# An audio tower in one launch: ringed projections, single-chain gates, weights loaded during layer norms, merged causal weights, three-pass recurrent inputs

### What does this kernel compute?

```python
# 0 token conv over 5 frames, relu, batch norm -> (4, 746, 128)
# 1 relative attention: qkv = group_norm(x @ W_qkv), 8 heads, relative embedding,
#   softmax, output group_norm(out) * scale + bias
# 2 mixture: conv router, 10 experts, top 2, shared conv expert
# 3 dense attention, one head                    softmax(q k^T * scale) x
# 4 pooled mixture, gates once for each batch:
#     a = softmax(x @ attn_w + attn_b, over positions); pooled = sum(a * x)
#     gates = softmax(pooled @ gate_w + gate_b); top 2, renormalised
# 5 dense attention, low rank
# 6 recurrent experts: router top 2 of 8; an LSTM over the 4 batches as steps
#     gates = xt @ Wi + h @ Wh + b
#     c = sigmoid(f) * c + sigmoid(i) * tanh(g); h = sigmoid(o) * tanh(c); y = h @ Wo + bo
# 7 causal attention, 16 heads of 32: y = x @ Wl[h] + bl[h]; q, k, v = y @ Wq[h], ...
#     out = softmax(causal(q k^T)) v; out @ Wo^T + bo
# 8 mixture: 8 experts, top 2, layer norms
```

### What does the change do?

A stage can list what it wants loaded early (`AHEAD`); the layer norm before it issues these loads. Stages 1 to 7 use it. The last layer norm stores the output chunk by chunk.

```diff
-def layer_norm(nc, K, name, src="hT", affine_d=None, add=False):
+def layer_norm(nc, K, name, src="hT", affine_d=None, add=False, out=None, ahead=()):
...
         def _(sp):
+            for tile, source in ahead:
+                sp.dma_start(tile[:], source).then_inc(K["ahead_in"], 16)
...
+            if out is not None:
+                for c, (b, half) in enumerate(CHUNKS):
+                    sp.wait_ge(moved, c + 1)
+                    sp.dma_start(h_chunk(out, b, half), h_chunk(hT, b, half)).then_inc(stored, 16)
+                sp.wait_ge(stored, N * 16)
```

```diff
-            with pe.Fori(0, B) as b:
-                pe.wait_ge(norm_done, b * 2 + 2)
-                for j in range(2):
...
-                for j in range(2):
-                    gn[j].pe(nc, pe, b)
...
+            for i in range(2 * B + 2):
+                if i < 2 * B:
+                    project(i)
+                if 1 <= i <= 2 * B:
+                    groups(i - 1)
+                if i >= 3 and i % 2 == 1:
+                    turn((i - 3) // 2)
...
+            zero_at = [(name, slot, t) for name in ("rel_bias", "rel_probs") for slot in range(2) for t in range(SKEW_TILES)]
+            sp.wait_ge(filled, 5)
+            for b in range(B):
+                for name, slot, t in zero_at[b::B]:
+                    sp.dma_start(scratch[name][slot, t], zeros[:]).then_inc(zeroed, 16)
+                sp.wait_ge(split_done, b + 1)
                 for s in range(NPART):
                     for row, src in ((s, 0), (s + NPART, 1)):
-                        sp.dma_start(lhs_d[bass.ds(b * HEADS0, HEADS0), row * QD:row * QD + QD, :],
+                        sp.dma_start(lhs_d[b * HEADS0:(b + 1) * HEADS0, row * QD:row * QD + QD, :],
```

```diff
+            for dst, src in zip(caus, ("caus_wl", "caus_bl", "caus_wqkv", "caus_wo", "caus_bo")):
+                sp.dma_start(dst[:], io[src]).then_inc(caus_in, 16)
             turns(sp, body)
...
+            sp.wait_ge(m_copied, GROUPS + 2)
+            sp.dma_start(scratch["caus_merged"], merged[:]).then_inc(kept, 16)
...
+            for b in range(B):
+                moments(b)
...
+            nc.tensor.matmul(g_ps[:, 0:B].unsqueeze(2), gavg[:], mv[:, :, 0:1], start=True, stop=True).then_inc(g_mean, 1)
...
+            nc.tensor.matmul(g_ps[:, B:2 * B], gavg[:], spread[:], start=True, stop=True).then_inc(g_var, 1)
```

```diff
-                nc.tensor.matmul(s_ps[0:1, 0:BANK], aw[:], zT[:, z0:z0 + BANK], start=True, stop=True)
...
-                pe.wait_ge(row_ready, b + 1)
-                nc.tensor.matmul(b_ps[:, 0:BANK], ones[:], row[:, 0:BANK], start=True, stop=True)
...
+                nc.tensor.matmul(s_ps[b % S][:, 0:BANK], aw_all[:], zT[:, z0:z0 + BANK], start=True, stop=True)
...
+            for b in range(B):
+                mm = nc.tensor.matmul(g_ps[0:1, b * E1:(b + 1) * E1], pooled[:, b:b + 1], gw[:], start=True, stop=True)
```

```diff
-                    mm = nc.tensor.matmul(bank, w[e % 2][:, g * P:(g + 1) * P], z, start=True, stop=(s == 0))
+                    mm = three_passes(nc, g_ps[n % RING][:, 0:HALF + 1], [part[:, g * P:(g + 1) * P] for part in wi[e % 2]], z, True, s == 0)
...
+        @block.gpsimd
+        def _(pool):
+            for n, x in enumerate(masked):
...
+                for j in range(2):
+                    nc.gpsimd.tensor_tensor(xm[n % XM_BUFS][j][:], z_parts[j][:, z_cols(s, i)].bitcast(F32),
+                                            row_wide(e, k, s, i), ALU.mult).then_inc(xm_ready, 1)
...
-                nc.vector.tensor_tensor(xm[n % 4][:], zT[:, LEAD + s * LP + i * HALF:LEAD + s * LP + i * HALF + HALF],
-                                        row(e, k, s, i), ALU.mult).then_inc(xm_ready, 1)
+            def split_weights(e):
...
+            def split_z(s, i):
```

```diff
+        merged, wo, shift = K["ahead"]
...
+                    stack(sp, m, 0)
+                    if m > 0:
+                        stack(sp, m, 1)
...
+                if n == -2:
+                    stack(act, 0, 1)
...
-            pe.wait_ge(filled, 4)
+            pe.wait_ge(w_in, 48)
             for n in range(-2, TURNS3 + 1):
+                if n == -1:
+                    pe.wait_ge(filled, 4)
```

More of the change, by code:

```diff
@@ L225, in layer_norm @@
                                "scaled", "moved", "dve_copied", "act_copied"))
+        stored = a.sem("stored")
         block = ctx.enter_context(nc.Block())
@@ L372, in audio_tower @@
         K["second_back"] = a.sems("second_back", B)
+        ahead_in = a.sems("ahead_in", len(STAGES))
         load_constants(nc, io, K)
         for n in range(len(STAGES)):
[L375 to L384, removed]
+            with ExitStack() as ctx_n:
+                early = Alloc(nc, ctx_n, f"early{n}")
+                K["ahead"] = [early.sb(f"w{i}", shape) for i, (shape, _) in enumerate(AHEAD.get(n, ()))]
+                K["ahead_in"] = ahead_in[n]
+                if n > 0:
+                    sources = [source(io, scratch) for _, source in AHEAD.get(n, ())]
+                    layer_norm(nc, K, f"ln{n}", ahead=list(zip(K["ahead"], sources)))
+                STAGES[n](nc, io, K, scratch)
 STAGES[0] = lambda nc, io, K, scratch: token_conv(nc, io, K)
@@ L547, in _, with project @@
         def _(pe):
-            pe.wait_ge(w_in, 64)
-            with pe.Fori(0, B) as b:
-                pe.wait_ge(norm_done, b * 2 + 2)
-                for j in range(2):
[L552 to L555, removed]
-                for j in range(2):
-                    gn[j].pe(nc, pe, b)
[L558 to L562, removed]
+            def project(i):
+                b, j = i // 2, i % 2
+                if i >= RING and (i - RING) % 2 == 0:
+                    pe.wait_ge(norm_done, i - RING + 1)
+                elif i >= RING:
+                    pe.wait_ge(turn_used, (i - RING) // 2 + 1)
+                x = x_ps[i % RING]
+                nc.tensor.matmul(x[:, 0:BANK], w[:, j, :], zT[:, b * LP + LEAD:b * LP + LEAD + BANK], start=True, stop=True)
+                nc.tensor.matmul(x[:, BANK:L], w[:, j, :], zT[:, b * LP + LEAD + BANK:b * LP + LEAD + L],
+                                 start=True, stop=True).then_inc(proj_done, 1)
@@ new lines, in groups, with turn @@
+            def groups(i):
+                g = group_cols(i)
+                pe.wait_ge(mean_in, i + 1)
+                nc.tensor.matmul(g[:, 0:1], gavg[:], work[i % 2][:, 0:1], start=True, stop=True).then_inc(g_mean, 1)
+                pe.wait_ge(spread_in, i + 1)
+                nc.tensor.matmul(g[:, 1:2], gavg[:], work[i % 2][:, 3:4], start=True, stop=True).then_inc(g_var, 1)
+            def turn(b):
+                pe.wait_ge(norm_done, 2 * b + 2)
+                for t in range(TILES):
+                    mm = nc.tensor.transpose(turned_cols(b)[:, t * P:(t + 1) * P], v[b % 2][:, t * P:(t + 1) * P], K["ident"][:])
+                mm.then_inc(turned, 1)
@@ L584, in _ @@
+            act.wait_ge(filled, 5)
+            for i in range(2 * B + 3):
+                if i >= 3 and i % 2 == 1 and (i - 3) // 2 < B:
+                    keep((i - 3) // 2)
+                if i < 2 * B:
+                    apply(i)
+                if i >= 4 and i % 2 == 0 and (i - 4) // 2 < B:
+                    store((i - 4) // 2)
         @block.vector
         def _(dve):
-            dve.sem_inc(turn_used, 1)
-            dve.sem_inc(split_done, 1)
-            dve.sem_inc(stacked, 16)
+            for x in qk + v:
+                nc.vector.memset(x[:, L:LP], 0.0).then_inc(filled, 1)
@@ L589, in _, with relative @@
             nc.vector.memset(zeros[:], 0.0).then_inc(filled, 1)
-            nc.vector.memset(qk[:], 0.0).then_inc(filled, 1)
-            nc.vector.memset(v[:], 0.0).then_inc(filled, 1)
-            dve.wait_ge(rel_in, 48)
+            dve.wait_ge(filled, 5)
+            once_chain = Chain(dve, once)
+            c = Chain(dve, chain)
+            def relative():
+                dve.wait_ge(rel_in, 48)
+                once_chain.link(nc.vector.tensor_scalar(relc[:], rel16[:], rel16[:, REL:REL + 1], None, ALU.subtract))
+                split3(nc, once_chain, [relp[:, i, :] for i in range(3)], relc[:], rel16[:], rel_split)
+                for t in range(SKEW_TILES):
+                    once_chain.link(nc.vector.tensor_tensor(relv[:, t, :], relv[:, t, :], relv0[:], ALU.subtract))
@@ L593, in _, with last @@
+            def last(b):
+                nc.vector.tensor_copy(parts[b % 2][:, 2, :], rest[:]).then_inc(split_done, 1)
+                dve.wait_ge(split_done, b + 1)
             dve.wait_ge(w_in, 64)
-            c = Chain(dve, once)
-            c.link(nc.vector.tensor_scalar(relc[:], rel16[:], rel16[:, REL:REL + 1], None, ALU.subtract))
-            split3(nc, c, [relp[:, i, :] for i in range(3)], relc[:], rel16[:], rel_split)
             c.link(nc.vector.tensor_tensor(cols[:, 1, 1:2], cols[:, 1, 1:2], relv_col[:], ALU.add))
-            for t in range(SKEW_TILES):
```

(111 more changed lines are left out.)

544 lines of the change are left out of this document (294 added, 250 removed).

### Where does the old version spend its time?

The page is one execution under the profiler, slowest core; times in us unless marked ns, Lnnn a source line. Parts: engine busy times, 40 slices in busy tenths (PEclk is TensorE's granted clock), DMA queues, the critical chain, the costliest instruction groups (busy, mean ns, idle before and its releaser), DMA issues. The chain is left out here.

```text
span 3021.5 us, 48207 instructions
## 1 busy us (share of the span) xinstructions
PE 2502.7 (83%) x16218; PEld 1707.1 (56%) x16266; DVE 1700.7 (56%) x3666; ACT 1324.0 (44%) x2799; POOL 202.5 (7%) x240
## 2 busy tenths in 40 slices
PE   5379999966799978768959999997599999973992
PEld 3245555534788866534745666664466666643881
DVE  3478888853436334522535777775477677653223
ACT  2167777752134214434614555553155555532441
POOL 0000000000410410000000000000100000003233
PEclk8579999987899988879969999998699999986996
DMA  1456666632336300001012123220432332202671
GB/s 54 138 167 191 192 196 194 192 115 94 102 93 205 90 14 3 1 28 30 1 57 104 76 83 145 76 76 5 104 81 65 82 73 63 63 3 71 206 220 47
DMA packets 166566, 286.93 MB, mean 95 GB/s; under 512 B 44652, under 2 KB 125924, under 8 KB 162292
## 3 DMA queue, kind: packets, MB, share of 16 engines
q1 hardware_dynamic: 152900, 262.80, 28.6%
q0 software_dynamic: 6144, 12.60, 1.4%
q10 hardware_dynamic: 7360, 9.44, 1.1%
HBM read 167.71 MB, written 79.86 MB: 82 GB/s over the span
## 5 line engine op out<-in xcount | busy, mean ns | idle before, releaser
L2975 ACT ACTIVATE lstm_gate<-lstm_g_ps,lstm_bias 128x373 f32<-128x373 f32 x368 | 210.1, 573 | 251.6 <-PE lstm_g_ps L2936 238.1
L3574 DVE TENSOR_REDUCE caus_nmx<-caus_a_ps 128x4 f32<-128x512 f32 (+5 forms) x352 | 215.9, 642 | 106.2 <-PE caus_a_ps L3390 103.6
L2936 PE MATMUL lstm_g_ps<-lstm_state,lstm_w 128*128 128x373 f32 x640 | 255.5, 481 | 6.7 <-DVE lstm_state L3058 4.1
L3525 ACT ACTIVATE caus_probsT<-caus_s_ps 128x512 f32<-128x512 f32 (+4 forms) x352 | 189.9, 559 | 149.5 <-PE caus_s_ps L3409 145.9
L2930 PE MATMUL lstm_g_ps<-lstm_xm,lstm_w 128*128 128x373 f32 x512 | 203.4, 479 | 0.0
L3390 PE MATMUL caus_a_ps<-caus_ks,caus_qs 96*128 96x128 f32 (+6 forms) x768 | 180.4, 327 | 10.5 <-DVE caus_nmx L3574 10.4
L3409 PE MATMUL caus_s_ps<-caus_qs,caus_ks 98*128 98x128 f32 (+6 forms) x768 | 186.1, 333 | 1.4 <-DMA caus_qs<-caus_nmT 1.0
L959 DVE TENSOR_REDUCE rel_nmax<-rel_s_ps 128x1 f32<-128x746 f32 x192 | 178.8, 931 | 7.7 <-PE rel_s_ps L797 0.8
L812 PE MATMUL rel_t_ps<-tower_ident,rel_probs 128*128 128x128 f32 x1152 | 169.3, 285 | 14.5 <-DVE rel_probs L939 10.2
L915 ACT ACTIVATE rel_probs<-rel_s_ps,rel_nmax 128x746 f32<-128x746 f32 x192 | 172.2, 897 | 2.8 <-DVE rel_nmax L959 2.7
L2936 PEld LDWEIGHTS lstm_g_ps<-lstm_state,lstm_w 128*128 128x128 f32 x640 | 122.7, 192 | 87.6 <-DVE lstm_state L3058 4.7
(11 more groups left out here) (477 smaller groups left out, 4930.3 us busy)
## 6 DMA issues: line engine op xcount, KB each, us to landing
lstm_row<-gates SPq DMA_DIRECT2D x16, 1536.0 KB, 13.8
moe_w<-in_moe_w SPq DMA_DIRECT2D x38, 578.0 KB, 3.9
moe_ew<-in_moe_w SPq DMA_DIRECT2D x33, 578.0 KB, 3.7
caus_qs<-caus_xh SPq DMA_DIRECT2D x128, 93.2 KB, 2.1
caus_ks<-caus_xh SPq DMA_DIRECT2D x128, 93.2 KB, 2.1
lstm_row<-gates SPq DMA_DIRECT2D x8, 1152.0 KB, 7.4
moe_x<-moe_xs SPq DMA_DIRECT2D x71, 128.0 KB, 3.7
moe_ys<-moe_yo SPq DMA_DIRECT2D x71, 128.0 KB, 1.7
```

The source lines that it names most:

```text
L2936: mm = nc.tensor.matmul(bank, w[e % 2][:, 4 * P + g * P:4 * P + (g + 1) * P], state[e % 2][k or 0][i][:], start=False, stop=True)
L2975: nc.scalar.activation(gate[x % 3][g][:], g_ps[n % RING][:, 0:HALF], ACT.Tanh if g == 2 else ACT.Sigmoid, bias=b[:, e, g:g + 1]).then_inc( ...
L3525: nc.scalar.activation(probsT[j][0:rows, heads[0]:heads[-1] + 1, q0 - j * P:q1 - j * P], heads_of(s_ps[at % 3][0:rows, :], heads, q1 - q0) ...
L3574: nc.vector.tensor_reduce(nmx[0:rows, slot, heads[0]:heads[-1] + 1, t:t + 1], heads_of(bank[0:rows, :], heads, k1 - k0), AX.X, ALU.max, ne ...
```

### What were the times without the change?

| what | value |
|---|---|
| time, median of 3 | 3025.84 us (3021.41 to 3027.02) |
| profiled execution, its own time / span | 3023.11 us / 3021.5 us |
| PE, DVE, ACT, POOL busy | 83%, 56%, 44%, 7% of the span |
| granted clock of TensorE, mean | 0.90 |
| relative projections, first load to the next block's first DMA | 66.7 to 154.5 us, clock 0.58, PE busy 31.4 us of 88 |
| relative output, first load to the last addition's end | 660.0 to 693.0 us, clock 0.50, PE busy 4.7 us of 34 |
| pooled gates | 1264.5 to 1316.9 us, clock 0.50 |
| recurrent layer, its part from 1700 to 1800 us | PE busy 99.6 us, DVE 73.9, ACT 51.2, POOL 0.0, clock 1.00 |
| causal weights, first load | 2112.7 us |
| addition of the causal shift, end | 2131.7 us |
| output, issue of the one store | 3015.6 us |

### What did the forecast say?

The prediction took the recurrent layer as bound by TensorE at full clock and the other stretches as chains of short waits, mostly at half clock. Its terms summed to -143 us, rounded to about 2885 us; 2855 to 2925 in 8 cases of 10.

### What happened to the run time?

Run time went down by 3.2%.

The changed kernel takes 2926.66 us (median of 9 runs, 2912.0 to 2938.15), the kernel before 3022.75 us in the same comparisons (10 runs): the ratio is 0.9679, with a 95% interval from 0.9659 to 0.9698. That is 96 us saved where 141 were forecast, and 1.7 us above the range. The profiled execution took 2924.44 us, with a span of 2922.6 us.

What follows compares the result with a forecast made beforehand.

Steps and rivals of the forecast that it cites:

- Relative projections: 10 to 11 us for each of four batches, -27: Relative projections: unrolled and interleaved, each of four batches takes 10 to 11 us where one took 16.7; -27 us.
- 368 input products x 0.11 us = 40 us: Recurrent layer: 368 input products each save 0.11 us, 40 us, less about 5 for VectorE's splits at the start; -35.
- VectorE gives 64 masks to GpSimd and stays near 75% busy: Recurrent layer: VectorE gives away 64 masks of 0.54 us, gets about 25 us of splitting, and stays near 75% busy.
- the way to a slower kernel: Recurrent stage: VectorE and GpSimd hold each other up, near 650 us instead of 500, kernel about 3065 us; slower 0.02.
- Pooled gates: Pooled gates: four batches in a pipeline and one tail take about 22 us instead of 52; -30 us.
- relative output: Relative output: one chain instead of four, 33 us to about 22; -11 us.
- output by chunk: End of the kernel: the output is stored by chunk; -3 us.
- contention of the early weights: Start of the relative attention: 2 MB of weights loaded then cost +3 us.
- Loads in four layer norms: Four more stages have their weights loaded ahead, about 2.5 us each; -10 us.
- Causal layer: Causal layer: projections begin at once, not 26 us after the weights' first load; half the first stacking moves to ScalarE's queue; -30.

### Why the prediction missed the time, though not the direction

The change saved 96 us where 141 were forecast. The main cause is that two of its largest parts ran into resources that the forecast had left out. The relative projections became bound by their own stores and took 89.1 us instead of 87.8, where 27 were to be saved. In the recurrent layer the products given to GpSimd made VectorE's own products up to 2.5 times as long (1.33 us instead of 0.54), and the layer saved 15.4 us instead of 35. Together that is 48 us, and the other terms were 5.6 us better than forecast in sum.

- **"Relative projections: 10 to 11 us for each of four batches, -27": wrong, the failed step.** The forecast took the issue time of twelve stores, 11.5 us, as nearly all that a batch costs (its -27 goes by 10 us a batch; 11 us would give -23), and left out what else stands in that queue, what else the issuing engine has to do, and how fast the transfers move. Before, a batch took 16.7 us and its stores moved at about 104 GB/s. They were felt even there: VectorE waited 10.1 us in all for ScalarE, mostly while it issued stores, and 6.3 us for stores to land. The unrolled chain is faster, and three things hold it. The 16 zero stores, which used to go out while nothing else could, stand ahead of each batch's stores: with them first again the block took 78.6 us. ScalarE issues six stores for 6 to 7 us before it frees the bank that TensorE waits for: with those stores on GpSimd's queue as well, it took 72.9 us. Then the batches were split 9.4 us apart, close to the forecast 10 to 11, and SyncE's queue of 48 stores, 0.88 us each, was what was left. And the stores kept the DMA engines half busy (173 GB/s at a share of 0.50, where nothing else ran): with their destination laid out so that 64 rows are one block they moved, zero stores among them, at 286 GB/s at a share of 0.91, and the block, otherwise as changed, took 81.7 us. All three together were not tried, so the 61 us that the forecast means for the block were never seen. With the old loop put back in the changed kernel, zeros first, the block took 88.5 us and the kernel 2925.56 us, so this part of the change is worth nothing as it stands, and 9.9 us with the zeros first in both.

  The Trainium skill, "DMA: Bandwidth & Descriptors", section "Why a DMA increments its semaphore by 16 and not by 1", has the rule for the third: the number of engines is the largest one up to 16 that divides the slowest dimension of both sides. Eight heads give eight engines, 64 rows give 16; the shares of 0.50 and 0.91 agree. By that rule the loads of the other layout, 12 and 6 pieces, use 12 and 6 engines. The attention did take 66.6 us longer with that layout, but its loads also took ScalarE 0.80 and 0.75 us to issue instead of 0.32 and 0.34, and the clock fell from 0.97 to 0.87, so how much of it is the number of engines stays open.
- **"368 input products x 0.11 us = 40 us": right.** The distance between two input products went from 1.25 to 1.14 us.
- **"VectorE gives 64 masks to GpSimd and stays near 75% busy": wrong, and the second failed step.** It was 86% busy, and TensorE, which had been busy for 59.8 of 60 us, was so for 56.9. While GpSimd multiplied, VectorE's own products of two SBUF tiles took 1.33 us instead of 0.54 (0.94 on average over the 80 of one line), though its addition with a PSUM operand stayed at 0.54. With 124 of the 128 masking products left out the layer took 471.0 us, 31 less than before and near the 35 forecast; VectorE's 23 us of waiting for a load were still there, and moving that wait alone didn't shorten the layer (489.4 us), though the clock then fell behind TensorE's new waits and hides up to about 10 us. So 15.7 of the 20 us missing from this term were the price of sharing; the other 4 are open, with that wait as one candidate. The Trainium skill, "SBUF — State Buffer", section "Who interferes with whom", states that a VectorE instruction with two SBUF inputs contends with a GpSimd instruction that reads SBUF, and that one with a single SBUF input, outside the 2-port modes, does not; the trace agrees, with 1.33 us and 0.54 us. The forecast had named this as the way to a slower kernel and priced it at 650 us for the layer, from a cast that took 2.58 us. It happened, but only the operations that met one of GpSimd's paid, and VectorE had been idle for 27% of the time, which took in most of it.
- **Pooled gates (-34.7 against -30), relative output (-11.6 against -11), output by chunk (-3.3 against -3), contention of the early weights (+3.5 against +3): right**, within 5 us. That the last one is contention was only read from the traces: the first load that the attention waits for took 2.4 us from issue to the first product before, and 5.9 us beside the early weights, 2 MB.
- **Loads in four layer norms: -16.1 against -10.** Each of the four was worth 4 us, not 2.5. Why was not tried; that both the wait for the load and its issue vanish would account for it.
- **Causal layer: -24.4 against -30.** The products start at once, but VectorE's first split of their result into a high and a low part stands behind two casts and then takes 3.08 us instead of 0.55 while GpSimd fills a tile. That this is the missing 5.6 us was only read from the trace and not tried.

### What carries over to other kernels?

When a chain is made faster, look up what its side traffic will do at the new pace: stores that cost little at 104 GB/s bound the block at 173, and a queue's idle head, where the zeros had stood for nothing, is the first thing that a tidier order gives away. Work moved to an engine that looks idle is free only if the two engines share nothing: count also what it adds to the neighbour's own operations, here 0.4 us on average on each of 80 products at one line. And change a layout in memory only after pricing both its writers and its readers: here the writers gained 7 us and the readers lost 67.

### What did the runs show of the hardware?

- A VectorE product of two SBUF tiles of 128x373 took 0.54 us alone and up to 1.34 us beside a GpSimd product of 128x374, which itself took 1.16 us on average, 0.97 to 1.41. A VectorE addition of an SBUF and a PSUM tile of the same size didn't change (536 ns).
- A VectorE bit-mask operation on 128x746 took 3.08 us beside a GpSimd fill of 2.65 us, and 0.54 us without it:

```profile
2046.79 3.08 DVE L3787 TENSOR_SCALAR caus_xh<-caus_x 128x746 uint32<-128x746 uint32 x1
...
2046.81 2.65 POOL L3745 MEMSET caus_ks<- 2x3072 f32 x1
...
2050.76 0.54 DVE L3787 TENSOR_SCALAR caus_xh<-caus_x 128x746 uint32<-128x746 uint32 x1
```

- A store of 64 rows of 1.5 KB to 8 pieces of HBM kept the DMA share at 0.50 (173 GB/s, nothing else running); the same rows to one piece, with zero stores beside them at first, reached 0.91 (286 GB/s).
- When transfers moved slowly, their issue stretched too: twelve stores took 7.8 us of SyncE's queue at best and 14.5 us at worst, in the changed kernel, and 9.5 us in the place of the 14.5 with the faster layout.
